# Graph message passing on one core: a second message buffer, TensorE's third radial layer one group later, and the list shift packed into the destination word

## The edit

`msg`, `hot16` and `cnt16` have two buffers. In the loop, `messages` of group g+1 is issued in VectorE's half for group g, between its second and third add; TensorE's sums of group g are interleaved with the third layer of group g+1 and the first two of group g+2. In `list_rows(1)` the shift of an edge is held in the upper bits of its destination word, which is one of the moved words, so that the separate update of the shift goes. The self part stays in `big` until all of it is there and is added in two operations after the list. ScalarE reads the placed words out of PSUM. The loop starts with a fixed count of turns, 11; with 25 groups these are all of them but the last three groups. The diff is cut; buffer allocation, semaphore names and bounds of register loads are left out.

```diff
+MIN_B = 12
+FIXED = (LEAD + MIN_B - 2) // 2
+assert 2 * (FIXED + sum(TURNS)) + 3 >= GROUPS and LEAD >= 4 and MIN_B <= TB // G
...
+        l1_ring = big[:, 0:SELF].rearrange("p (s b c) -> p s b c", s=2, c=C)
+        self_part = big[:, SELF:SELF_END].rearrange("p (b c) -> p b c", c=C)
+        def lin1_to(b):
+            start = b % (2 * XB) * C
+            step = SELF + b * C - start
+            return big[:, start:start + 2 * step].rearrange("p (k n) -> p k n", k=2)[:, :, 0:C]
...
+        msg0 = sb("msg0", [P, G, 2 * C])
+        msg = [msg0[:, :, :], carve(G, 2 * C)]
+        hot16 = [hot16_0, carve(G * WIN // 2).bitcast(BF16).rearrange("p (t n) -> p t n", t=G)]
...
-        def edge_loop(engine, name, loops_n, turn, step):
+        def edge_loop(engine, name, loops_n, turn, step, fixed=FIXED):
+            with engine.Fori(0, fixed) as k:
+                turn(k)
             done = engine.alloc_register(name)
-            engine.reg_mov(done, 0)
+            engine.reg_mov(done, fixed)
             def some(length):
                 with engine.If(loops_n - engine.snap(done) >= length):
@@ -285,14 +302,10 @@
                     engine.reg_add(done, done, length)
                 engine.sem_inc(step, 1)
-            with engine.If(loops_n >= MANY):
+            with engine.If(loops_n > fixed):
                 for length in TURNS:
-                    if length >= MANY:
-                        some(length)
+                    some(length)
             engine.sem_inc(step, 1)
-            for length in TURNS:
-                if length < MANY:
-                    some(length)
         def each_chunk(engine, groups, first_of, chunks, work):
...
-                    nc.scalar.activation(lss[:, B % 2, b % XB, :], ps_ls[b % 2], ACT.Copy, scale=a_norm[:, b:b + 1]).then_inc(s_lsb, 1)
+                    nc.scalar.activation(lin1_to(b), ps_ls[b % 2].rearrange("p (k c) -> p k c", k=2), ACT.Copy, scale=a_norm[:, b:b + 1]).then_inc(s_lsb, 1)
                 act.wait_ge(s_lsb, last)
-                act.dma_start(l1_v[:, first:last, :], lss[:, B % 2, 0:last - first, 0:C]).then_inc(s_ltab[B % 2], 16)
+                act.dma_start(l1_v[:, first:last, :], l1_ring[:, B % 2, 0:last - first, :]).then_inc(s_ltab[B % 2], 16)
...
-            act.wait_ge(s_pay, 2)
-            nc.scalar.memzero(big[:, TABLE_END:FC * AGGW]).then_inc(s_zero, 1)
+            late_weights()
+            act.wait_ge(s_lists, 1)
+            nc.scalar.memzero(big[:, SELF_END:place_at]).then_inc(s_zero, 1)
+            nc.scalar.memzero(big[:, place_end:FC * AGGW]).then_inc(s_zero, 1)
             hot_copy(0, 0)
-            act.wait_ge(s_placed, 1)
             times_first(0, 0, 0)
-            def half(i, s, ahead=True, following=True, settled=0):
+            act.wait_ge(s_pay, 1)
+            nc.scalar.memzero(big[:, place_at:place_end]).then_inc(s_zero, 1)
+            for k in range(2):
+                act.wait_ge(s_ltab[k], 16 * ((NXB + 1 - k) // 2))
+            for k in range(2):
+                act.wait_ge(s_base, k + 1)
+                nc.scalar.memzero(big[:, 0:SELF_HALF] if k == 0 else big[:, SELF_HALF:SELF_END]).then_inc(s_zero, 1)
+            def placed_read(c):
+                if c >= 1:
+                    act.wait_ge(s_lstb, 16 * c)
+                    act.wait_ge(s_recb, c)
+                act.wait_ge(s_plp, 2 * c + 1)
+                nc.scalar.activation(rec_b[:, :, SH:SH + W4], ps_b4.rearrange("p f t -> p t f"), ACT.Copy).then_inc(s_plr, 1)
+                act.wait_ge(s_plp, 2 * c + 2)
+                nc.scalar.activation(packed[:, :, :], ps_b3[:, 1:3, :], ACT.Copy).then_inc(s_plr, 1)
+                nc.scalar.activation(rec_b[:, :, 0], ps_b3[:, 0, :], ACT.Copy).then_inc(s_plr, 1)
+                act.wait_ge(s_plr, PLR * c + PLR)
+            groups_b = act.value_load(plan[0:1, 4:5], min_val=MIN_B, max_val=GROUPS - GA)
+            placed_read(0)
+            each_chunk(act, groups_b, lambda c: GB * c, CHB, placed_read)
+            act.sem_inc(s_placed, 1)
+            def half(i, s, ahead=True, following=True):
                 g = 2 * i + s
+                if ahead:
+                    sines(g + 2)
+                    first_layer_in(g + 2)
                 if following:
                     times_first(g + 1, 1 - s, i + s)
                 if ahead:
-                    sines(g + 2)
-                    first_layer_in(g + 2)
+                    first_layer(g + 2)
+                if following:
                     hot_copy(g + 1, 1 - s)
-                    layers(g + 2)
-                elif following:
-                    act.wait_ge(s_settled, settled)
-                    hot_copy(g + 1, 1 - s)
+                if ahead:
+                    second_layer(g + 2)
...
-                def add_self(batches=1):
-                    for B in range(added[0], added[0] + batches):
-                        lo, hi = XB * B, min(XB * B + XB, NBLK)
-                        dve.wait_ge(s_lsb, hi)
-                        v.tensor_tensor(base[:, lo:hi, :], base[:, lo:hi, :], lss[:, B % 2, 0:hi - lo, C:2 * C], ALU.add).then_inc(s_base, 1)
-                    added[0] += batches
...
+                    v.scalar_tensor_tensor(out=dst_shift[:, PAD:PAD + n], in0=shift[:, PAD:PAD + n], scalar=float(2 ** 13), in1=pay3[:, 2, PAD:PAD + n],
+                                           op0=ALU.mult, op1=ALU.add).then_inc(s_lists, 1)
+                    dve.wait_ge(s_lists, 1)
                     dve.wait_ge(s_attr[1], 32)
                 for k in range(STEPS[q]):
                     far = 2 ** k
-                    link(v.tensor_scalar(bit[:, far:w], shift[:, far:w], k, 1, ALU.logical_shift_right, ALU.bitwise_and))
-                    link(v.tensor_tensor(move[:, far:w], bit[:, far:w], shift[:, far:w], ALU.mult))
                     if q == 1:
-                        link(v.tensor_tensor(took[:, 0:w - far], move[:, far:w], shift[:, 0:w - far], ALU.is_ge))
+                        link(v.tensor_scalar(took[:, 0:w - far], dst_shift[:, far:w], 13 + k, 1, ALU.logical_shift_right, ALU.bitwise_and))
                         did(v.copy_predicated(pay4[:, 0:w - far, :], took[:, 0:w - far].unsqueeze(2).broadcast_to([ROWS, w - far, W4]), pay4[:, far:w, :]))
-                        did(v.copy_predicated(pay3[:, :, 0:w - far], took[:, 0:w - far].unsqueeze(1).broadcast_to([ROWS, W3, w - far]), pay3[:, :, far:w]))
-                    link(v.tensor_tensor(shift[:, 0:w - far], shift[:, 0:w - far], move[:, far:w], ALU.max))
-                    if q == 1:
-                        between(k, norm, add_self)
-                link(v.scalar_tensor_tensor(out=bit[:, 0:w], in0=place[:, 0:w], scalar=end_place[:, 0:1], in1=shift[:, 0:w], op0=ALU.is_lt, op1=ALU.mult))
+                        link(v.copy_predicated(pay3[:, :, 0:w - far], took[:, 0:w - far].unsqueeze(1).broadcast_to([ROWS, W3, w - far]), pay3[:, :, far:w]))
+                        between(k, norm)
+                    else:
+                        link(v.tensor_scalar(bit[:, far:w], shift[:, far:w], k, 1, ALU.logical_shift_right, ALU.bitwise_and))
+                        link(v.tensor_tensor(move[:, far:w], bit[:, far:w], shift[:, far:w], ALU.mult))
+                        link(v.tensor_tensor(shift[:, 0:w - far], shift[:, 0:w - far], move[:, far:w], ALU.max))
                 if q == 0:
+                    link(v.scalar_tensor_tensor(out=bit[:, 0:w], in0=place[:, 0:w], scalar=end_place[:, 0:1], in1=shift[:, 0:w], op0=ALU.is_lt, op1=ALU.mult))
                     link(v.scalar_tensor_tensor(out=at_place[:, 0:w], in0=bit[:, 0:w], scalar=row_base[:, 0:1], in1=place[:, 0:w], op0=ALU.add, op1=ALU.add))
                     link(v.scalar_tensor_tensor(out=edge_no, in0=bit[:, 0:w], scalar=0.0, in1=at_place[:, 0:w], op0=ALU.is_gt, op1=ALU.mult))
                 else:
-                    v.scalar_tensor_tensor(out=pay4[:, :, :], in0=bit[:, 0:w].unsqueeze(2).broadcast_to([ROWS, w, W4]), scalar=0.0, in1=pay4[:, :, :],
-                                           op0=ALU.is_gt, op1=ALU.mult).then_inc(s_pay, 1)
-                    v.scalar_tensor_tensor(out=pay3[:, :, :], in0=bit[:, 0:w].unsqueeze(1).broadcast_to([ROWS, W3, w]), scalar=0.0, in1=pay3[:, :, :],
-                                           op0=ALU.is_gt, op1=ALU.mult).then_inc(s_pay, 1)
+                    link(v.scalar_tensor_tensor(out=kept, in0=place[:, 0:w], scalar=end_place[:, 0:1], in1=dst_shift, op0=ALU.is_lt, op1=ALU.mult))
+                    for f in range(W4):
+                        v.scalar_tensor_tensor(out=pay4[:, :, f], in0=kept, scalar=float(2 ** 13) - 0.5, in1=pay4[:, :, f],
+                                               op0=ALU.is_gt, op1=ALU.mult).then_inc(s_pay, 1)
+                    for f in range(W3):
+                        v.scalar_tensor_tensor(out=pay3[:, f, :], in0=kept, scalar=float(2 ** 13) - 0.5, in1=pay3[:, f, :] if f < 2 else kept,
```

(143 more changed lines are left out.)

75 lines of the change are left out of this document (34 added, 41 removed).

## The program it belongs to

```python
h = jnp.maximum(_layernorm(x), 0.0)                       # 6250 x 128
rbf = cut * sin(d * freqs) / (d * freqs)                  # 8 per edge; cut = 0 beyond CUTOFF
t = silu(rbf @ fc_w1 / sqrt(8)); t = silu(t @ fc_w2 / 8)
w00, w01, w10, w11 = split(t @ fc_w3 / 8, 4)              # 4 x 32 per edge
sc = h @ sc_w;  l1 = h @ lin1_w                           # self part and part to gather
gs, gv = l1_s[src], l1_v[src]
msg_s = [w00 * gs * sh0, w11 * (gv . sh1) / sqrt(3)]
msg_v = [w01 * gs * sh1, w10 * gv * sh0]
agg = segment_sum(msg, dst) / max(count(dst), 1)
out = x + sc + tanh(agg_s @ alpha_w) * (agg @ lin2_w)
```

## Where the time went without the edit

| | |
|---|---|
| median of 3 runs | 660.74 us (655.75 to 662.18) |
| profiled execution | 658.81 us, its span 657.1 us |
| TensorE (PE) busy | 417.3 us, 64% |
| VectorE (DVE) busy | 474.3 us, 72% |
| ScalarE (ACT) busy | 210.9 us, 32% |
| GpSimd (POOL) busy | 320.0 us, 49% |
| chain that ended last, by engine | DVE 31%, PE 26%, issue 16%, POOL 10%, ACT 7%, DMA 5% |
| granted TensorE clock, whole span | 0.815 |

### One profiled run, no edit

How to read it: one execution, slowest core, us unless ns; L and a number is a source line. 1 busy time by engine, 2 the same in 40 slices (tenths; PEclk the granted TensorE clock), 3 DMA queues, 4 the chain that set the end, 5 groups by cost and what they waited for, 6 DMA issues and landing times.

```text
span 657.1 us, 8525 instructions
## 1 busy us (share of the span) xinstructions
PE 417.3 (64%) x2183; PEld 329.4 (50%) x2183; DVE 474.3 (72%) x1095; ACT 210.9 (32%) x478; POOL 320.0 (49%) x336
## 2 busy tenths in 40 slices
PE   0523858570058927778677677777758677776495
PEld 0312645450036926556566555655547565554495
DVE  7988799999995147776777766667666786776345
ACT  3411434435114123333333333333333333333000
POOL 4006777777748006464645645465544454644000
PEclk9956576865556959797988897989797997979688
DMA  9970212221110011111111111111111111111024
GB/s 202 365 172 3 43 36 42 40 54 37 25 28 10 5 37 41 30 46 30 45 31 35 44 30 42 26 42 30 38 38 36 36 36 32 40 32 32 2 60 139
DMA packets 38936, 34.38 MB, mean 52 GB/s; under 512 B 15517, under 2 KB 34563, under 8 KB 38513
## 3 DMA queue, kind: packets, MB, share of 16 engines
q0 software_dynamic: 9472, 13.52, 9.2%
q1 hardware_dynamic: 22396, 13.96, 8.9%
q10 hardware_dynamic: 7020, 6.35, 3.0%
HBM read 23.32 MB, written 10.43 MB: 51 GB/s over the span
## 4 chain that ended last, share of the span: by engine, by line
DVE 31%; PE 26%; issue 16%; POOL 10%; ACT 7%; DMA 5%; DVEq 4%; POOLq 0%; ACTq 0%
POOL hT L472 9%; PE ps L1310 7%; DMA hT<-l_tab,src_g 5%; DVE work L823 5%; PE ps L1328 4%; PE ps L1304 4%; ACT work L636 3%; PE ps L1403 3%; DVEq L1125 3%; PE ps L1230 3%; PE ps L1301 2%; DVE work L822 2%; DVE big L819 2%; DVE big L824 2%; DVE ps L821 2%
## 5 line engine op out<-in xcount | busy, mean ns | idle before, releaser
L472 POOL DMA_INDIRECT hT<-l_tab,src_g x200 | 206.9, 1035 | 206.9 <-DVE src_g L926 151.3
L1328 PE MATMUL ps<-work 128*128 128x144 f32 x800 | 131.9, 311 | 53.0 <-DVE big L1003 25.2
L1328 PEld LDWEIGHTS ps<-work 128*128 128x128 f32 x800 | 111.8, 203 | 62.3 <-DVE big L1003 33.6
L477 POOL DMA_INDIRECT rec_st<-rec_tab,ids x96 | 105.5, 1099 | 72.8 <-DVE ids L876 43.8
L636 ACT ACTIVATE work<-hT,recw 128x128 f32<-128x128 f32 x200 | 61.1, 388 | 143.7 <-DMA hT<-l_tab,src_g 122.0
L1003 DVE TENSOR_TENSOR big<-big,ps 128x432 f32 x100 | 60.5, 605 | 49.5 <-PE ps L1331 37.3
L1310 PE MATMUL ps<-w,work 128*128 128x256 f32 x200 | 71.8, 522 | 17.2 <-ACT work L662 17.2
L1310 PEld LDWEIGHTS ps<-w,work 128*128 128x128 f32 x200 | 49.7, 261 | 54.2 <-ACT work L662 45.5
L1266 PE MATMUL ps<-wl,hT 128*128 128x256 f32 x98 | 36.6, 519 | 32.9 <-ACT lss L595 32.9
L1304 PE MATMUL ps<-work,w 128*128 128x512 f32 x50 | 37.4, 839 | 17.2 <-ACT work L660 17.2
L822 DVE COPY_PREDICATED work<-ps,work 125x4092 f32<-125x4092 int32 (+9 forms) x10 | 43.0, 4302 | 0.3
(11 more groups left out here) (194 smaller groups left out, 669.3 us busy)
## 6 DMA issues: line engine op xcount, KB each, us to landing
hT<-l_tab,src_g POOLq DMA_INDIRECT x200, 2.6
base<-in_x SPq DMA_DIRECT2D x4, 768.0 KB, 13.5
l_tab<-lss ACTq DMA_DIRECT2D x12, 256.0 KB, 2.3
rec_tab<-big ACTq DMA_DIRECT2D x1, 2716.0 KB
out_x<-base SPq DMA_DIRECT2D x6, 448.0 KB
rec_st<-rec_tab,ids POOLq DMA_INDIRECT x96, 2.4
work<-in_edge_attr SPq DMA_DIRECT2D x1, 1442.0 KB
big<-in_edge_attr SPq DMA_DIRECT2D x1, 1358.0 KB
```

Source lines behind the costliest of these rows:

```text
L472: po.indirect_dma_start(gath[:, s, t, :], None, l1_tab, bass.IndirectOffsetOnAxis(src_g[:, s, t:t + 1], 0)).then_inc(s_gat[s], 16)
L477: po.indirect_dma_start(rec_st[:, g, REC * t:REC * t + REC], None, rec_tab, bass.IndirectOffsetOnAxis(ids[:, G * g + t:G * g + t + 1], 0)) ...
L1328: mm(ps_s[q % 2][:, c, :], msg[:, 2 * q + t, P * c:P * (c + 1)], hot[:, s, 2 * q + t, :], start=(t == 0), stop=(t == 1))
```

## Timing with the edit

Run time went down by 8.9%.

The changed kernel took 601.28 us (median of 4 runs, 598.5 to 601.52), the kernel before 660.0 us (median of 4, with one run more than above). The ratio is 0.911, with a 95% interval of 0.905 to 0.916. The profiled execution's span went from 657.1 to 599.7 us.

A forecast was written before the change was run, and what follows sets the result against it. Bounds: VectorE's list until placement at 208 us, and the loop's 24 intervals filling 370 us. Savings of 38 us ahead of the loop and 29 us in it give 594 us; fewer branches make 592, range 571 to 615.

The forecast's parts named there:

- an earlier start of the loop: Ahead of the loop: it would start near 204 us instead of 242, 38 us earlier.
- a shorter loop: In the 24 group intervals: 14.2 us each instead of 15.4, VectorE setting the pace, saving 29 us.
- shorter rounds: In VectorE's ten list rounds: shift update, product and bit extraction go, 1.8 us a round with gaps, 18 us.
- no self adds between them: In VectorE's list: thirteen self adds of 0.69 us leave, 9 us; their replacement runs while TensorE places.
- a placement that waits for the first masked word alone: Between the last list round and placement: no wait for the 4.43 us mask and group 1's third layer, some 6 us sooner.
- packing the word: In VectorE's list before placement: packing adds about 1 us.
- first group's messages leave this stretch: Between placement and first sum: group 0's messages come before the loop, so the 6 us wait from 236.3 to 242 goes.
- some 6 us of branches mostly stay: At the loop's entry, before group 0's messages: the 6.12 us of branches would mostly stay.
- gathers and radial layers leave the path: In the loop: with messages a group ahead, neither holds up a group any longer; no separate size given.
- 1.37 us for the register reads: In each loop group on VectorE: reading the window registers costs 1.37 us, part of 13.9 us a group.
- fewer branches in the loop: In the loop: fewer branches save a little more, taking the forecast from 594 to 592 us.
- The danger named: In the loop: TensorE waits for ScalarE between interleaved layers, clock drops; 17.5 us a group, loop loses 50 us, 673 us whole.

## Review

### Why the prediction was right, and where its parts were off

Foretold were 592 us, 571 to 615, by an earlier start of the loop (38 us) and a shorter loop (29 us). The changed kernel took 601.28 us. The parts measured 40.6 and 15.8 us. The first is close partly by luck, as two misses in it cancel; the second is half of what was foretold.

**Main cause, ahead of the loop: 40.6 of 57.4 us.** The kernel is faster mainly because VectorE's ten rounds of moving the payload words became shorter, so that TensorE's placement, and with it the loop, starts sooner. The prediction said that VectorE's list is the path to the placement, and that shorter rounds, no self adds between them and a placement that waits for the first masked word alone would start it 33 us sooner, less 1 us for packing the word. It started 30.0 us sooner (208.27 to 178.29 us). With the shift held apart again in the ten rounds, and nothing else undone, placement began 17.4 us later and the first sum of the loop 17.1 us later, against the 18 us foretold for the packing. The other 12.6 us were not undone one by one; durations account for them. The self adds were foretold as 13 of 0.69 us, 9 us; their rows overlap, and together they took 8.1 us (six pairs of 1.3 us and one of 0.29). The stretch from the first mask operation to placement is 6.6 us shorter (10.1 to 3.5 us), against 6 foretold. The packing operation takes 1.07 us back, and the list began 1.0 us later (76.33 instead of 75.29 us).

Between the end of placement and the first sum lay 13.7 us before and 2.9 us after. The prediction said that the first group's messages leave this stretch, 6 us, and that some 6 us of branches mostly stay. The messages did leave it. The branches did not stay, and this step failed: VectorE's idle time at the entry fell from 6.12 to 0.93 us. With the conditional pieces put back in place of the fixed count it was 5.29 us again, and the first sum came 5.5 us later. These 4.8 us that were not foretold cover for the placement, which came 2 us later than foretold. In the run with the pieces put back the instruction queue of the profile moved 20 packets, as in the kernel before, against 15 in the changed kernel. The Trainium skill, Runtime: NRT & Kernel Launch, "Instruction fetch mechanics", says that a taken branch to a target outside the prefetched pages stalls until the page has come. The 5.29 us and the 20 packets agree with it, but no run separates fetching from the branch itself.

**The loop: right in mechanism, too large in size.** The prediction said that with messages a group ahead gathers and radial layers leave the path and VectorE sets the pace. In the steady groups that holds: with one message buffer, and the messages behind the fourth add, the kernel took 663.69 us, 62.4 us more, at 17.1 us a group. This is also slower than the 15.4 us of the kernel before, so with one buffer the new order gains nothing. With VectorE's one-hot comparison moved ahead of the register reads the kernel took 579.15 us, 22.1 us less, which it could not if TensorE's own queue set the pace. TensorE is close behind, though: in that run the fourth add waited 1.40 us for it in 4 of 17 groups.

Foretold were 14.2 us a group; the mean was 14.74 us (353.8 us by 24). These terms explain it:

- The steady pace was 14.43 us, near the 14.2 foretold, but its terms were not. The sum was 10.8 us of busy time, 1 us of short gaps, 1.37 us for the register reads, 0.7 us for span and branch, and 0.3 us because TensorE nearly fills the group. The 1.37 us were taken over from the old order, where a comparison of 1.35 us ran while VectorE's sequencer read the registers. In the new order only 0.2 us operations precede the reads, and the gap was 2.6 us. Busy time was 10.69 us and the gap for span and branch 0.65 us, as foretold; the short gaps were 0.5 us, half of what was foretold, and no wait for TensorE came on top. So a term that was 1.25 us too small stood against terms that were together about 1 us too large, and the nearness of the pace is luck. The rest is 5.5 us in 24 intervals.
- One early group took 20.6 us, 6.2 us over the steady pace, since its gather was late. The prediction took gathers to be off the path everywhere; this step failed. GpSimd was behind because one gather instruction lasted 18.69 us, from 177.21 us on, beside VectorE's seven masks and two self adds. Without the two adds a gather lasted 9.97 us there, the group took 15.0 us and the kernel 595.56 us, 5.7 us less. The start of the loop did not move by it (201.90 us): placement sets that start, and GpSimd's queue set the third group's.
- Where the fixed count ends, one interval took 17.55 us, 3.1 us more than the steady ones. The last two intervals are shorter by 1 us each. A further 2 us were foretold for fewer branches in the loop; with the conditional pieces back, the one slow border cost 3.7 us against these 3.1, so about 0.6 us shows.

These make about 13 us, and 353.8 us is 13.0 us more than 24 times 14.2. The end stage behind the last group's first sum went from 45.3 to 44.2 us, as foretold nearly unchanged.

The danger named, that TensorE's waits between interleaved layers lengthen a group to 17.5 us, did not come about: the granted clock in the loop was 0.89 against 0.88 before. With a single message buffer a group did take 16.6 to 17.5 us, with a clock of 0.80.

### What to carry to other kernels

When one engine becomes the pace setter, cost its queue by the new neighbours of every register read: here four reads behind 0.2 us operations showed as a gap of 2.6 us, the same reads behind a 1.35 us operation as about half. A second buffer pays by letting the consumer's next work stand ahead of the last waits of this group, so move the work in program order as well. What starts a stage sooner can uncover a supply that was early enough before: here 17.1 us of a later start cost only 12.5 us, since the late gather was hidden again (the third group took 15.0 us instead of 20.6).

### What the runs showed of the hardware

GpSimd's gather mostly took 0.94 us. It lasted 18.69 us beside 18 us of VectorE operations that follow each other without a gap, each with two inputs in SBUF (seven masks of 1,024 words, two additions of 3,072 and 3,200). It ended at 195.90 us, 0.9 us after VectorE had begun the first operation behind the additions that reads PSUM (195.01 us). Without the additions this operation began at 188.19 us and the gather ended at 189.09 us, again 0.9 us later. The Trainium skill, SBUF — State Buffer, "Who interferes with whom", says that a VectorE instruction with two SBUF inputs contends with a GpSimd instruction that reads SBUF. By that rule, the trace agrees, as the gather reads its indices there. The same section infers that a `tensor_tensor` does not stall descriptor generation; here two of them, the additions, held back the end of a gather by 6.8 us, and the measurement decides for this kernel's gathers.

Such a row of operations does not always hold a gather for its whole length. In the kernel before, two masks of 4.43 and 3.35 us followed each other as closely (199.51 and 203.86 us), and a gather begun at 200.60 us ended at 204.76 us, 0.9 us after the second had begun. Why GpSimd got its turn between these two and not between the seven shorter ones was not tried.
